# A graph kernel counts its edges two strips at a time, and does three jobs earlier than it did

## The chip, the cores and the metric

The kernel runs on one core of a Trainium2 chip. Its engines are TensorE (PE), VectorE (DVE), ScalarE (ACT), GpSimd (POOL) and SyncE (SP), which only issues transfers; each has its own stream of instructions, and they wait for each other on semaphores. The metric is the device time of one execution in microseconds (us); less is better.

## The reference

A graph of 3125 nodes with 32 features and 53125 directed edges (`src`, `dst`, a type of 86 and a weight). Two layers, each followed by a residual addition and a layer norm. Cut to what matters:

```python
# layer 0, for every edge e
msg   = einsum('eb,ebo->eo', w_comp[etype], einsum('ei,bio->ebo', h[src], weight))
x_hat = h[src] @ A1_w.T + A1_b
y_hat = h[dst] @ A2_w.T + A2_b + rel_emb[etype]
a     = tanh(relu(sum(x_hat * y_hat, -1) / sqrt(32)))
nei   = segment_sum(a[:, None] * msg, dst)
last_e = segment_max(arange(E), dst)              # the last edge of each node
curr  = h[src[last_e]] @ self_loop_weight
x1    = layernorm(h + relu(where(in_deg > 0, nei + curr, 0)))
# layer 1
out   = layernorm(x1 + segment_sum(weight[:, None] * (x1[dst] - x1[src]), src))
```

## The kernel before

The edges are padded to 416 chunks of 128. In SBUF they lie as 104 rows of 512 (partition p holds the four chunks 4p to 4p+3). The work has four parts.

**The preparation** does two things at once. *The sort* orders all edges by destination. It is a bitonic sort of 16 rounds on VectorE: each pass is one minimum (L1083) and one maximum (L1084) over 128x256. Rounds 1 to 9 (45 passes) stay inside a partition. Rounds 10 to 16 need the other direction too, so TensorE turns the keys (`turn_keys`, L725: four transposes into `sort_ps`) twice per round. That makes 14 turns and 91 more passes, and VectorE opens with L1109 after an even turn and with L1116 after an odd one. *The count* finds how many edges each node has, and in which chunk its last edge lies. Node n is written as row n // 25 and slot n % 25. For each of the 104 rows of edges, TensorE forms distances between the edges' rows and slots and all possible ones (`measure`: L698 with 512 columns, L699 with 200, both with 28 partitions of features `feat_m`, from seven features of four chunks), ScalarE turns them into one-hots with a Relu (`sharpen`, L895, 128x712 into `hots`), and TensorE multiplies the one-hots (`tally`, L709, four matmuls of 50 columns) into `cnt_ps`. TensorE's stream holds everything in one order: 26 rows of counting, then the first turn, then 2 to 9 rows between the turns (`shares`). Seven products of node features with the weights (`multiply`: L733 and L735 each, copied out at L900) stand ahead of the first seven turns.

**The bridge to stage one**, after the sort: VectorE adds up the counts, gets the place of each node's first edge (`start_u`) and last edge (`end_u`, L1151), then the chunk of its last edge (`last_chunk`, L1178). POOL scatters 25 blocks of rows into `fill_tab` (L623), gathers `start_rows` (L627), and starts the gathers of stage one.

**Stage one** runs over 104 groups of four chunks. POOL gathers 416 blocks (`gx`, L634) through four buffers. In each slot t of the loop VectorE does four products (`times_x`, L1199), `weigh` and `add_up` of group t-1, and `fill_y`, `add_rel`, `multiply_y` of group t+1.

**Between the stages** POOL makes three rounds of 25 indirect gathers: `rows` from `chunk_tab` by `last_chunk` (L644), `curr` from `self_tab` by `last_src` (L649), and `nei` from `scan_tab` by `end_u` (L654). VectorE's `find_last_src` stands between the first and the second: five blocks of five L1256 and three more. **Stage two** then gathers 416 blocks of `x1_tab` (L663) and scatters into PSUM with 3744 matmuls (L856).

Of the kernel before, what the change touches and what calls it, by code (L numbers as in the profile page):

```python
# [45 lines left out]
def graph_kernel(nc, x, src, dst, etype, weight, bases, w_comp, self_w, a1_w, a1_b, a2_w, a2_b, rel_emb, out):  # L46
# [20 lines left out]
    DW = W + GC * 2 * SLOTS  # L67
    assert SPAN_N % 2 == 0 and SLOTS * (HALF_SPANS + 1) <= 512
# [9 lines left out]
    feat_tab = nc.dram_tensor("feat_tab", [FEATS, H, W], BF16).ap()  # L78
# [5 lines left out]
    with ctx:  # L84
# [87 lines left out]
        sort_words = early_at[0]  # L172
# [4 lines left out]
        row_f = early([P, W])  # L177
        row_sq = early([P, W])
        slot_f = early([P, W])
        slot_sq = early([P, W])  # L180
        feat = early([P, FEATS, W], BF16)
        sort_end = early_at[0]
        feat_m = early([FEATS * GC, H, P], BF16)
        row_c = early([FEATS * GC, GC, P], BF16)
        slot_c = early([FEATS * GC, VARIANTS, GC * 2 * SLOTS], BF16)
        hots = [early([P, DW], BF16) for i in range(2)]
        key = [early([P, W]) for i in range(2)]
        key_i = early([P, W], I32)
        high_half = early([P, W // 2])
# [17 lines left out]
        cnt_a = early([P, SLOTS])  # L207
# [11 lines left out]
        span_no = early([P, SPAN_N, SLOTS])  # L219
        last_f = early([P, SLOTS])  # L220
        cq_i = early([FEATS * GC, 2], I32)
        cq_f = early([FEATS * GC, 2])
        coef = early([FEATS * GC, 8])
        m_id = early([FEATS * GC, GC])
        m_mask = early([FEATS * GC, GC])
        line_f = early([FEATS * GC, P])
        line_sq = early([FEATS * GC, P])
        line_hi = early([FEATS * GC, P], BF16)
        line_lo = early([FEATS * GC, P])
        line = early([FEATS * GC, P])  # L230
        line_s = early([FEATS * GC, SLOTS])
        span_w_i = early([FEATS * GC, SPANS], I32)

# [11 lines left out]
        span_f = after([P, 2, HALF_SPANS * SLOTS])  # L245
# [6 lines left out]
        keyed = late([P, SLOTS, P])  # L252
# [31 lines left out]
        dist = [ps[:, 2 * i:2 * i + 2, :].rearrange("p a c -> p (a c)")[:, 0:DW] for i in range(2)]  # L284
        cnt_ps = ps[:, 4:6, :]
        sort_ps = ps[:, 6, :]
        prod_ps = ps[:, 7, :]
# [30 lines left out]
        row_f_ready = sem("row_f_ready")  # L318
        row_sq_ready = sem("row_sq_ready")
        hi_ready = sem("hi_ready")  # L320
        pool = sem("pool")
# [3 lines left out]
        feat_loaded = sem("feat_loaded")  # L325
# [4 lines left out]
        idx_ready = sem("idx_ready")  # L330
# [88 lines left out]
        def slots(eng, slot, first, last):  # L419
# [11 lines left out]
            peeled(range(first, 4))  # L431
            with eng.Fori(1, GROUPS // 4 - 1) as i:
# [12 lines left out]
        TURNS = len(sides) - 1  # L445

        table = "(r s) f -> r s f"

        @block.sync
        def _(sp):  # L450
            def load_edges(tile, ap, s):
                sp.dma_start(tile[0:96, :], ap[0:96 * W].rearrange("(p w) -> p w", w=W)).then_inc(s, 16)
                sp.dma_start(tile[96:FULL, :], ap[96 * W:FULL * W].rearrange("(p w) -> p w", w=W)).then_inc(s, 16)
                sp.dma_start(tile[FULL:FULL + 1, 0:TAIL], ap[FULL * W:E].rearrange("(p w) -> p w", p=1)).then_inc(s, 16)

            sp.wait_ge(edges_padded, 1)
            load_edges(dst_n, dst, dst_loaded)
            sp.wait_ge(edges_padded, 2)
            load_edges(src_n, src, src_loaded)
            sp.wait_ge(edges_padded, 3)  # L460
            load_edges(typ_n, etype, typ_loaded)
            sp.wait_ge(edges_padded, 4)
            load_edges(wgt_n, weight, wgt_loaded)
# [4 lines left out]


            sp.wait_ge(feat_ready, 2)  # L470
            sp.wait_ge(act_feat, 2)
            sp.dma_start(feat_tab.rearrange("k p w -> p k w"), feat[0:H, :, :]).then_inc(feat_stored, 16)
            sp.wait_ge(feat_stored, 16)
            for k in range(FEATS):
                sp.dma_start(feat_m[k * GC:(k + 1) * GC, :, :], feat_tab[k].rearrange("p (m l) -> m p l", m=GC)
                             ).then_inc(feat_loaded, 16)
# [84 lines left out]
        def _(po):  # L561
            g = nc.gpsimd
            small = dict(allow_small_or_imprecise_dtypes=True)
            done = [0]

            def link(ins):

                done[0] += 1
                ins.then_inc(pool, 1)
                po.wait_ge(pool, done[0])  # L570

            g.iota(ident_i[:, :], [[1, P]], base=0, channel_multiplier=-1).then_inc(pool_const, 1)
            g.iota(h_i[:, :], [[1, P]], base=0, channel_multiplier=0).then_inc(pool_const, 1)
            g.iota(p_i[:, :], [[0, 1]], base=0, channel_multiplier=1).then_inc(pool_const, 1)
# [5 lines left out]
            g.iota(rep_i[:, :, :], [[1, NB], [0, D]], base=0, channel_multiplier=-1).then_inc(pool_const, 1)  # L580
            po.wait_ge(dst_loaded, 48)
            g.tensor_scalar(high_i[:, :], dst_n[:, :], 16, None, ALU.add).then_inc(high_ready, 1)
            po.wait_ge(src_loaded, 48)
            link(g.tensor_scalar(low_i[:, :], src_n[:, :], P, None, ALU.mult))
            po.wait_ge(typ_loaded, 48)
            g.tensor_tensor(low_i[:, :], low_i[:, :], typ_n[:, :], ALU.add).then_inc(low_ready, 1)
            po.wait_ge(row_ready, 1)
            g.tensor_scalar(row_f[:, :], row_i[:, :], -ROW0, None, ALU.add).then_inc(row_f_ready, 1)
            g.tensor_copy(chunk_n[:, :, 0:P], dst_n[:, :].rearrange("p (m l) -> p m l", m=GC)).then_inc(nat_ready, 1)
            po.wait_ge(row_f_ready, 1)  # L590
            po.wait_ge(nat_ready, 1)
            link(g.tensor_scalar(slot_sq[:, :], row_f[:, :], -float(SLOTS), -float(SLOTS * ROW0 + SLOT0), ALU.mult, ALU.add))
            link(g.tensor_tensor(slot_f[:, :].rearrange("p (m l) -> p m l", m=GC),
                                 slot_sq[:, :].rearrange("p (m l) -> p m l", m=GC), chunk_n[:, :, 0:P], ALU.add))
            g.tensor_copy(feat[:, 6, :], slot_f[:, :])
            g.tensor_tensor(feat[:, 5, :], slot_f[:, :], slot_f[:, :], ALU.mult)
            g.memset(feat[:, 3:5, :], 1.0).then_inc(feat_ready, 1)
            po.wait_ge(hi_ready, 1)
            g.tensor_tensor(feat[:, 1, :], row_sq[:, :], feat[:, 0, :], ALU.subtract).then_inc(feat_ready, 1)
            g.tensor_copy(src_nf[:, :], src_n[:, :]).then_inc(nat_ready, 1)  # L600
# [7 lines left out]
            g.iota(span_no[:, :, :], [[SPANS, SPAN_N], [0, SLOTS]], base=0, channel_multiplier=0, **small  # L608
                   ).then_inc(pool_const, 1)
# [60 lines left out]
        def _(pe):  # L670
# [13 lines left out]
            for ps_b, cols in ((2, lambda m: chunk_n[0:H, m, 0:P]), (3, lambda m: src_nf[0:H, m * P:(m + 1) * P]),  # L684
                               (0, lambda m: wgt_n[0:H, m * P:(m + 1) * P])):
                for m in range(GC):
                    last = te.transpose(ps[:, ps_b, m * H:(m + 1) * H], cols(m), ident[0:H, 0:H])
# [26 lines left out]
            def count(first, last):  # L714
# [4 lines left out]
                if last == H:  # L719
                    tally(H - 1)  # L720
# [689 lines left out]
```

## Time and profile before

| | |
|---|---|
| median of 3 runs | 1490.01 us (1486.11 to 1490.11) |
| the profiled execution | 1480.42 us, its span 1478.6 us |
| preparation and fills, up to the gather of `start_rows` | 237.96 us |
| stage one: gathers begin, last one issued | 239.28 us, 780.95 us |
| the three rounds of 25 gathers: first and last issued | 782.20 us, 878.43 us |
| stage two: gathers begin | 887.02 us |

A row of the timeline gives the start, the duration, the engine, the line and the operation, output before input with partitions x elements. The time in square brackets is the idle time of the engine ahead of it and what ended it. SPq is SyncE issuing transfers. The profiled execution is 9.6 us shorter than the median of the runs.

### The profile page before, as it was taken

How to read it: one execution, taken by the hardware profiler on the slowest of the kernel's cores; microseconds unless marked ns; L12 is line 12 of the kernel's file. 1: busy time of each engine (PE TensorE's matmuls, PEld its weight loads, DVE VectorE, ACT ScalarE, POOL GpSimd, SP SyncE). 2: the span in 40 equal slices, each digit the busy share in tenths (PEclk: the TensorE clock that was granted, in tenths of full speed). 3: DMA queues.
4: the chain of work that ended last, by engine and by line, in shares of the span. 5: the costliest groups of instructions: out<-in, count | busy, mean ns of one | idle time of the engine just before them, and what ended most of it. 6: DMA issues, size and time to landing. Idle time of an engine off the chain costs nothing.

```text
span 1478.6 us, 34342 instructions
## 1 busy us (share of the span) xinstructions
PE 1117.8 (76%) x11241; PEld 679.4 (46%) x11241; DVE 1040.8 (70%) x2640; ACT 825.6 (56%) x1482; POOL 952.1 (64%) x968
## 2 busy tenths in 40 slices
PE   1499842988898888888887006888888888888885
PEld 0133311444444444444443004666666666666663
DVE  9636861777777777777777445777777767776776
ACT  1345531555555555555553006777777777777773
POOL 5000037777777777777777767777777777777772
PEclk9999999999999999999998557999999999999998
DMA  2622034555555555555555111111111111111110
GB/s 60 217 41 34 1 67 93 104 108 107 107 103 103 105 102 103 101 103 101 103 106 120 21 23 13 13 13 13 12 13 13 13 12 13 13 13 12 13 13 15
DMA packets 214121, 86.58 MB, mean 59 GB/s; under 512 B 188357, under 2 KB 204712, under 8 KB 213961
## 3 DMA queue, kind: packets, MB, share of 16 engines
q0 software_dynamic: 36912, 45.90, 17.9%
q1 hardware_dynamic: 176887, 39.90, 13.6%
q10 hardware_dynamic: 290, 0.41, 0.1%
q8 instruction: 13, 0.21, 0.1%
q14 instruction: 19, 0.16, 0.0%
HBM read 67.01 MB, written 19.13 MB: 58 GB/s over the span
## 4 chain that ended last, share of the span: by engine, by line
POOL 38%; PE 24%; issue 20%; DVE 17%; DVEq 1%; DMA 1%; ACT 0%; POOLq 0%
POOL gx L663 29%; PE ps L781 8%; PE ps L771 3%; PE ps L789 3%; DVE yT L1204 3%; DVE sumT L1226 3%; PE ps L698 3%; DVE yr L1210 2%; DVE prod L1215 2%; POOL arena L649 2%; POOL fill_tab L623 2%; POOL arena L644 2%; POOL arena L654 2%; PE ps L765 1%; PE ps L709 1%
## 5 line engine op out<-in xcount | busy, mean ns | idle before, releaser
L856 PE MATMUL ps<-arena 128*128 128x272 bf16 (+2 forms) x3744 | 478.1, 287 | 177.4 <-DVE arena L1326 177.3
L663 POOL DMA_INDIRECT gx<-x_tab,idx_dst x416 | 432.9, 1041 | 139.7 <-issue 132.1
L856 PEld LDWEIGHTS ps<-arena 128*128 128x128 bf16 x3744 | 357.2, 98 | 298.9 <-DVE arena L1326 212.6
L634 POOL DMA_INDIRECT gx<-src_tab,sidx x416 | 397.7, 956 | 145.2 <-issue 107.1
L1326 DVE TENSOR_TENSOR arena<-arena 128x1020 bf16<-128x1020 bf16 x416 | 283.7, 683 | 0.0
L1199 DVE TENSOR_TENSOR z<-ps,xsT 128x512 f32<-128x512 f32 x416 | 275.0, 682 | 10.2 <-issue 6.6
L973 ACT ACTIVATE arena<-iota_k,arena 128x384 bf16<-128x384 f32 x416 | 230.1, 600 | 8.6 <-PE ps L856 8.6
L976 ACT ACTIVATE arena<-arena,ones 128x1536 bf16<-128x1536 bf16 x104 | 163.9, 1576 | 3.4
L623 POOL DMA_INDIRECT fill_tab<-arena,start_u x25 | 25.1, 1002 | 179.5 <-DVE end_u L1151 172.2
L1343 DVE TENSOR_TENSOR arena<-gx,w_all 128x136 f32<-128x136 f32 x104 | 31.2, 300 | 154.4 <-DMA gx<-x_tab,idx_dst 154.4
L765 PE MATMUL ps<-compT,rep 48*128 48x512 bf16 x416 | 130.9, 396 | 0.0
L781 PE MATMUL ps<-z,base_w 128*32 128x128 f32 x3328 | 121.8, 290 | 5.4 <-DVE z L1199 1.2
L934 ACT ACTIVATE attT<-ps 128x128 f32<-128x128 f32 x104 | 28.9, 278 | 170.2 <-PE ps L771 170.2
L895 ACT ACTIVATE arena<-ps 128x712 bf16<-128x712 f32 x104 | 79.3, 764 | 71.7 <-PE ps L699 71.7
L1335 DVE TENSOR_SCALAR arena<-iota_lx,arena 128x340 bf16<-128x340 bf16 x416 | 108.5, 303 | 0.0
L1220 DVE SCALAR_TENSOR_TENSOR valT<-attT,ps 128x128 f32<-128x128 f32 x104 | 29.9, 287 | 111.4 <-PE ps L781 111.4
L781 PEld LDWEIGHTS ps<-z,base_w 128*32 128x32 f32 x3328 | 93.6, 115 | 29.2 <-issue 16.2
L967 ACT ACTIVATE arena<-arena 128x136 bf16<-128x136 f32 x104 | 32.8, 316 | 124.8 <-DVE arena L1343 124.8
L915 ACT ACTIVATE type_hot<-types_b,type_neg 86x512 bf16<-86x512 bf16 x104 | 74.3, 714 | 46.4 <-DMA types_b<-type_tab 46.4
L771 PE MATMUL ps<-prod,block_ones 128*128 128x128 f32 x208 | 51.3, 329 | 56.7 <-DVE prod L1215 56.7
L698 PE MATMUL ps<-arena 28*128 28x512 bf16 x104 | 62.6, 602 | 26.9 <-issue 26.9
L939 ACT ACTIVATE sum_rows<-ps 128x128 f32<-128x128 f32 x104 | 28.9, 278 | 88.2 <-PE ps L821 86.8
(243 smaller groups left out, 1395.4 us busy)
## 6 DMA issues: line engine op xcount, KB each, us to landing
types_b<-type_tab SPq DMA_DIRECT2D x104, 86.0 KB
fill_tab<-arena SPq DMA_DIRECT2D x8, 832.0 KB, 10.1
gx<-src_tab,sidx POOLq DMA_INDIRECT x416
fill<-fill_tab SPq DMA_DIRECT2D x104, 64.0 KB, 2.0
scan_tab<-sum_rows SPq DMA_DIRECT2D x104, 64.0 KB
gx<-x_tab,idx_dst POOLq DMA_INDIRECT x416
keep_all<-keep_tab SPq DMA_DIRECT2D x4, 768.0 KB, 15.4
src_tab<-x_sb SPq DMA_DIRECT2D x4, 400.0 KB, 10.5
```

The costliest lines, as they stand in the source:

```text
L634: g.indirect_dma_start(gx[b][:, c % STREAMS, :], None, src_tab, bass.IndirectOffsetOnAxis(sidx[:, c:c + 1], 0)).then_inc(gathered[b], 16)
L663: g.indirect_dma_start(g1[b][:, c % GC, :], None, x1_tab, bass.IndirectOffsetOnAxis(idx_dst[:, c:c + 1], 0)).then_inc(gathered1[b], 16)
L698: te.matmul(d[:, 0:W], feat_m[:, p, :], row_c[:, :, :].rearrange("k m j -> k (m j)"), start=True, stop=True)
L765: te.matmul(rep_ps[:, k, :], rep[:, k * P:(k + 1) * P], compT[b][:, :], start=True, stop=True).then_inc(rep_ready, 1)
L771: te.matmul(score_ps, block_ones[:, :], prod[b][:, :], start=True, stop=True).then_inc(score_ready, 1)
L781: m = te.matmul(msg_ps[j * D:(j + 1) * D, :], base_w[:, k, :], z[b][:, k, j * P:(j + 1) * P], start=(k == 0), stop=(k == KT - 1))
L856: m = te.matmul(sums[h], row_hot[b][:, j, h * P:(h + 1) * P], spread[b][:, j, a, 0:cols], start=False, stop=True, skip_group_check=True)
L973: m = sc.activation(row_hot[b][:, j, :], iota_k[:, :], ACT.Abs, bias=neg_k[:, bass.ds(t * GC + j, 1)])
L976: sc.activation(row_hot[b][:, :, :], row_hot[b][:, :, :], ACT.Relu, bias=ones[:, 0:1], scale=-1.0).then_inc(hot_ready1, 1)
L1199: v.tensor_tensor(z[b][:, k, :], rep_ps[:, k, :], xsT[b][:, :], ALU.mult).then_inc(z_ready, 1)
L1326: v.tensor_tensor(spread[b][:, j, :, :].rearrange("p a (l f) -> p a l f", f=LW), slot_hot[b][:, j, :].rearrange("p (l f) -> p l f", f=LW). ...
L1335: m = v.tensor_scalar(slot_hot[b][:, j, :], iota_lx[:, :, :].rearrange("p l f -> p (l f)"), lo_all[:, bass.ds(t * GC + j, 1)], None, ALU.i ...
```

## The change

Two rows of edges are now counted in one step: rows i and i + 52. Their features lie on partitions 0 to 27 and 32 to 59 of `feat_m`, so the two 512-column matmuls use different strips of 32 rows of the array; one matmul over all 60 partitions gives both sets of slot distances (400 columns); one Relu covers 128x1424; eight matmuls of 50 columns tally. `hots` has three buffers instead of two, and a step's tally comes two steps later. The features are stored in another layout and loaded by four transfers with long runs (before: seven, of 256-byte pieces); they are computed on VectorE and ScalarE ahead of the sort, not on POOL. The seven products stand ahead of all counting. Signs, small constants and splits move from before or after the sort into its turns. The sums of the counts, the node places and the chunks of the last edges are computed in front of turns 10, 11 and 12 of 0 to 14. On POOL the `rows` round moves from behind stage one to a place ahead of it, right behind the fills; `find_last_src` moves into VectorE's slots 4, 8, 12, 16 and 20 of stage one.

The core of the diff:

```diff
-            def measure(p):
-                need(pe, hot_ready, p - 1)
-                d = dist[p % 2]
-                te.matmul(d[:, 0:W], feat_m[:, p, :], row_c[:, :, :].rearrange("k m j -> k (m j)"), start=True, stop=True)
-                te.matmul(d[:, W:DW], feat_m[:, p, :], slot_c[:, p % VARIANTS, :], start=True, stop=True
+            def measure(i):
+                pe.wait_ge(feat_loaded[0 if i < FIRST_FEATS else 1], 16 * 2)
+                need(pe, hot_ready, i - 1)
+                for h in range(2):
+                    te.matmul(dist[i % 2][:, h * W:(h + 1) * W], feat_m[h * UP:h * UP + KP, i, :],
+                              row_c[h * UP:h * UP + KP, :, :].rearrange("k m j -> k (m j)"), start=True, stop=True)
+                te.matmul(dist[i % 2][:, 2 * W:DW], feat_m[:, i, :], slot_c[:, i % VARIANTS, :], start=True, stop=True
                           ).then_inc(dist_ready, 1)
+                if i >= 2:
+                    tally(i - 2, 0)
+                    tally(i - 2, 1)
...
-            shares = [26] + [n for k in range(6) for n in (2 + k // 2, 7)]
-            shares += [9, H - sum(shares) - 9]
+            shares = [22, 1, 5, 1, 5, 2, 5, 3, 5]
+            shares += [HH - sum(shares)]
...
+            for i in range(HH):
+                act.wait_ge(dist_ready, i + 1)
+                need(act, hot_used, i - 2)
+                sc.activation(hots[i % 3], dist[i % 2], ACT.Relu).then_inc(hot_ready, 1)
...
+            between = {0: make_signs, 1: make_rest, 2: split_small, 3: make_rep, PLACE: total_counts, PLACE + 1: place_nodes,
+                       PLACE + 2: find_last_chunk}
...
-            ve.wait_ge(keep_in, 16 * 2 * STREAMS)
-            slots(ve, slot, -1, GROUPS + 1)
...
+            ve.wait_ge(keep_in, 16 * 2 * STREAMS)
+            slots(ve, slot, -1, GROUPS + 1, 24, {4 * q + 4: lambda q=q: find_last_src(q) for q in range(QS)})
```

What the engines now have in a row, at three places. First TensorE around the first turn of the keys. Before (L698 and L699 measure, L709 tally, L733 and L735 the product, L725 the turn):

```order
L698 MATMUL ps<-arena 128x512
L699 MATMUL ps<-arena 128x200
L709 MATMUL ps<-arena 128x2x25 x4
L733 MATMUL ps<-arena 128x384
L735 MATMUL ps<-arena 128x384
L725 MATMUL ps<-ident,arena 128x128 x4
L698 MATMUL ps<-arena 128x512
```

In the changed kernel (L700 and L702 measure, L690 tally, L719 the turn):

```order
L700 MATMUL ps<-arena 128x512 x2
L702 MATMUL ps<-arena 128x400
L690 MATMUL ps<-arena 128x2x25 x8
L719 MATMUL ps<-ident,arena 128x128 x4
L700 MATMUL ps<-arena 128x512 x2
L702 MATMUL ps<-arena 128x400
L690 MATMUL ps<-arena 128x2x25 x8
L719 MATMUL ps<-ident,arena 128x128 x4
```

The product is gone from in front of the turn, and one step of two rows stands between the first two turns.

Second, VectorE in the changed kernel ahead of turn 11, with the last pass of round 15's first half (L1131, L1132), the node places (L1106 to L1114) and the opening of the next half (L1168). Before, these nine rows stood behind the whole sort, as L1143 to L1151.

```order
L1131 TENSOR_TENSOR arena<-arena 128x256
L1132 TENSOR_TENSOR arena<-arena 128x256
L1106 COPY arena<-ps 128x1
L1107 TENSOR_SCALAR arena<-arena 128x25
L1108 TENSOR_TENSOR arena<-arena 128x25
...
L1112 CAST start_u<-arena 128x25
L1113 TENSOR_SCALAR arena<-arena 128x25
L1114 CAST end_u<-arena 128x25
L1168 COPY arena<-ps 128x256
```

The places are found with four turns of the sort (11 to 14) still to come.

Third, POOL's transfers, all of them. Before:

```order
L623 DMA fill_tab<-arena,start_u 56448x32 x25
L627 DMA arena<-dst_tab,arena 104x32
L634 DMA gx<-src_tab,sidx 128x160 x416
L644 DMA arena<-chunk_tab,last_chunk 128x256 x25
L649 DMA arena<-self_tab,arena 128x32 x25
```

In the changed kernel:

```order
L608 DMA fill_tab<-arena,start_u 56448x32 x25
L614 DMA arena<-chunk_tab,last_chunk 128x256 x25
L618 DMA arena<-dst_tab,arena 104x32
L625 DMA gx<-src_tab,sidx 128x160 x416
L635 DMA arena<-self_tab,arena 128x32 x25
```

The 25 gathers of `rows` have changed sides with the 416 of stage one; nothing was added or dropped.

## Rows read from the trace of the kernel before

**Rows 1.** The page: the span.

```profile
span 1478.6 us, 34342 instructions
```

**Rows 2.** Waits, 0 to 230 us: who waits, for whom, us, times, longest.

```profile
POOL fill_tab L623 <- DVE end_u L1151: 172.2, 1, 172.2
...
DVE arena L1109 <- PE ps L725: 37.6, 7, 25.7
...
DVE arena L1116 <- PE ps L725: 19.4, 7, 4.6
```

**Rows 3.** Timeline, first 58 us: start us, us, engine, line, operation.

```profile
10.73 1.73 PE L678 MATMUL ps<-ident,x_sb 128*128 128x128 f32 x7 [10.73 <-DMA x_sb<-in_x_dram]
...
20.72 0.74 DVE L1083 TENSOR_TENSOR arena<-arena 128x256 f32<-128x256 f32 x1
...
31.99 19.62 SPq L475 DMA_DIRECT2D arena<-feat_tab  x7
...
57.52 0.58 PE L698 MATMUL ps<-arena 28*128 28x512 bf16 x1 [26.92 <-issue]
```

**Rows 4.** Timeline of one counting step: PE and ACT.

```profile
60.38 0.60 PE L698 MATMUL ps<-arena 28*128 28x512 bf16 x1
...
60.78 0.37 PE L699 MATMUL ps<-arena 28*128 28x200 bf16 x1
...
61.08 0.35 PE L709 MATMUL ps<-arena 128*128 128x50 bf16 x4
61.19 0.76 ACT L895 ACTIVATE arena<-ps 128x712 bf16<-128x712 f32 x1 [0.22 <-PE ps L699]
...
61.36 0.60 PE L698 MATMUL ps<-arena 28*128 28x512 bf16 x1
```

**Rows 5.** Timeline around the first turn of the keys.

```profile
82.94 1.63 PE L733 MATMUL ps<-arena 128*128 128x384 f32 x2
...
84.50 1.64 PE L735 MATMUL ps<-arena 1*128 1x384 f32 x2
...
86.18 0.49 ACT L900 ACTIVATE arena<-ps 128x384 f32<-128x384 f32 x1 [2.55 <-PE ps L735]
...
87.22 0.69 DVE L1109 TENSOR_TENSOR arena<-ps,arena 128x512 f32<-128x512 f32 x1 [25.73 <-PE ps L725]
```

**Rows 6.** Timeline: a turn at which DVE comes last, and the sort's end.

```profile
180.16 1.11 PE L725 MATMUL ps<-ident,arena 128*128 128x128 f32 x4 [0.75 <-DVE arena L1084]
...
181.31 0.69 DVE L1109 TENSOR_TENSOR arena<-ps,arena 128x512 f32<-128x512 f32 x1 [1.21 <-PE ps L725]
...
198.72 0.43 DVE L1127 TENSOR_SCALAR arena<-arena 104x512 int32<-104x512 int32 x1
```

**Rows 7.** Timeline of POOL and DVE from the node places on.

```profile
204.14 0.18 DVE L1151 CAST end_u<-arena 128x25 uint32<-128x25 f32 x1
...
205.29 1.21 POOL L623 DMA_INDIRECT fill_tab<-arena,start_u  x1 [172.23 <-DVE end_u L1151]
...
237.96 1.01 POOL L627 DMA_INDIRECT arena<-dst_tab,arena  x1 [0.31 <-issue]
```

**Rows 8.** Timeline of POOL after the last gather of stage one.

```profile
782.20 0.95 POOL L644 DMA_INDIRECT arena<-chunk_tab,last_chunk  x1 [0.30 <-issue]
...
814.68 0.94 POOL L649 DMA_INDIRECT arena<-self_tab,arena  x1 [0.30 <-issue]
```

**Rows 9.** Timeline of DVE at the end of stage one.

```profile
803.03 0.29 DVE L1220 SCALAR_TENSOR_TENSOR valT<-attT,ps 128x128 f32<-128x128 f32 x1 [1.01 <-PE ps L781]
...
806.92 1.37 DVE L1256 SCALAR_TENSOR_TENSOR arena<-arena,node_id 128x128 f32<-128x128 f32 x5
...
809.54 1.39 DVE L1256 SCALAR_TENSOR_TENSOR arena<-arena,node_id 128x128 f32<-128x128 f32 x5
```

**Rows 10.** Two lines of 512-column bf16 matmuls: ns min/median/max.

```profile
L698 PE MATMUL ps<-arena x104: 580/602/626, 57.5 to 198.9; 28*128 28x512 bf16 x104
...
L765 PE MATMUL ps<-compT,rep x416: 376/386/631, 251.5 to 803.1; 48*128 48x512 bf16 x139
```

More of the change, by code:

```diff
@@ L324, in graph_kernel @@
         feat_stored = sem("feat_stored")
-        feat_loaded = sem("feat_loaded")
+        feat_cleared = sem("feat_cleared")
+        feat_loaded = [sem(f"feat_loaded{i}") for i in range(2)]
         x_turned = sem("x_turned")
@@ L417, in pairs, with slots @@
                     step(2 * i + b, b)
-        def slots(eng, slot, first, last):
+        def slots(eng, slot, first, last, head=4, extra={}):
             def at(t, i, u):
@@ L714, in count @@
-            def count(first, last):
-                for p in range(first, last):
-                    measure(p)
-                    if p > 0:
-                        tally(p - 1)
-                if last == H:
-                    tally(H - 1)
+            for j in range(NT):
+                ns = min(4, SLOTS - 4 * j)
+                into = ps[:, 2 + j % 4, 0:ns * TABW]
+                need(pe, products_copied, j - 3)
+                te.matmul(into, xT[0:ns * D, j, :], prod_w[0:ns * D, 0:ns, :].rearrange("p s c -> p (s c)"),
+                          start=True, stop=False)
+                te.matmul(into, one_row[:, :], bias_row[:, 0:ns, :].rearrange("p s c -> p (s c)"),
+                          start=False, stop=True).then_inc(products_ready, 1)
@@ new lines, in _, with tally @@
+            te.matmul(cnt_ps[:, 0:512], zeros[:, :], zrow[:, :], start=True, stop=True)
+            pe.wait_ge(products_copied, NT)
+            pe.wait_ge(count_const, 1)
+            def tally(i, h):
+                span = i // VARIANTS
+                first, step = (span, HALF_SPANS - span) if h == 0 else (HALF_SPANS, span + 1)
+                into = cnt_ps[:, first * SLOTS:(first + 2 * step) * SLOTS].rearrange("p (a s) -> p a s", a=2)[:, :, 0:SLOTS]
+                hot = hots[i % 3]
+                if h == 0:
+                    pe.wait_ge(hot_ready, i + 1)
+                for m in range(GC):
+                    at = W * 2 + h * SW + m * 2 * SLOTS
+                    last = te.matmul(into, hot[:, h * W + m * P:h * W + (m + 1) * P],
+                                     hot[:, at:at + 2 * SLOTS].rearrange("p (a s) -> p a s", a=2),
+                                     start=False, stop=True, skip_group_check=True)
+                if h == 1:
+                    last.then_inc(hot_used, 1)
@@ L722, in turn_keys @@
+            def count(first, last):
+                for i in range(first, last):
+                    measure(i)
+                if last == HH:
+                    for i in (HH - 2, HH - 1):
+                        tally(i, 0)
+                        tally(i, 1)
             def turn_keys(n):
```

492 lines of the change are left out of this document (234 added, 258 removed).

## The prediction, made before the changed kernel had run

> **What bounds the kernel now.** I read the waits of the first 230 us first, because all but two of the edits lie there. They name two losers [rows 2]. POOL stands idle for 172.2 us until VectorE has the node places, and VectorE waits 37.6 + 19.4 = 57.0 us for turned keys, 25.7 us of it at the first turn. The timeline then says why. TensorE begins to count at 57.5 us, when the features have come back through DRAM [rows 3], and has 26 rows and one product ahead of the first turn; so VectorE, ready at 87.22 - 25.73 = 61.5 us, goes on at 87.2 [rows 5]. From there to the sort's end at 198.7 it takes 111.5 us [rows 5, 6], of which 57.0 - 25.7 = 31.3 are waits and 80.2 are passes. A turn at which VectorE comes last costs it 1.2 us of waiting [rows 6], so 13 turns need only 15.6 of the 31.3.
>
> After the sort the counts are added up, the places are ready at 204.3 us, and then POOL issues without a break: 25 fills from 205.29 to 237.96 (32.7 us), then `start_rows` and stage one [rows 7]. Between the stages it is POOL again: the `rows` round takes 814.68 - 782.20 = 32.5 us, directly behind the last gather of stage one, and `curr` directly behind it [rows 8]. So the ends that count are: when the places are ready, and how many indirect transfers POOL has on each side of stage one.
>
> **One counting step.** Today a row costs 61.36 - 60.38 = 0.98 us, as a ring [rows 4]: Relu 0.76, 0.11 until the tally, four tallies 0.28, then the next measure with 0.81 until its Relu can start; two rows in flight, 1.96 / 2 = 0.98. In the new step the Relu covers 1424 columns instead of 712. From 384 columns at 0.49 us [rows 5] and 712 at 0.76 I get 0.82 ns per column, so 1.36 us. TensorE's part by today's spacings [rows 4]: one 512-column strip 0.40 if both strips run together, 400 columns 0.33 (at the same 0.78 ns per column: 0.31), eight tallies 0.56, together 1.3 us. The third `hots` buffer takes the tally out of the ring. ScalarE therefore sets the step: c = 1.36 us, where two rows take 1.96 now. Below, the bound is today's 0.76 for a Relu if its length were fixed; above, today's 1.96. That two strips of rows run side by side is shown by no row of this case; if they don't, TensorE sets 1.36 + 0.40 = 1.76. I take the first, with less than certainty.
>
> Here the Trainium skill speaks for and against. TensorE: Matmul & The Clock Gate (Part 3) says that matmuls whose operands lie in different groups of 32 rows start about 4 ns apart, which would make the strips free. TensorEngine Tiling (Key Properties) says that a change of the tiling mode, not just of the tile, drains the engine, and the new step goes through three groupings (32, 64, 128 rows). The trace's measure to tally to measure passes two such changes inside 0.98 us and every part of the ring is accounted for above, so by the row a drain is under a tenth of a microsecond and by the rule it may reach a matmul's latency; what that would give is the last rival.
>
> **When the places are ready.** The chain, in us:
> - Products. The transposes of x start at 10.7 [rows 3] and last 1.7; ScalarE copies them only after it has issued the weight loads, which wait for VectorE to build the sort key: about 15.2, my estimate. One product costs 84.50 - 82.94 = 1.56 for its first matmul and as much for its second, 3.1 together [rows 5]; six and a quarter of them take 19.5. Counting starts at about 35.4 instead of 57.5. The features no longer matter: stored some 17 us earlier by my estimate, and read back in four long-run loads instead of seven that took until 57.5 [rows 3].
> - First turn. One measure (1.0), 20 steps of 1.36 (27.2), a last measure and tally (1.3), the turn (1.2): VectorE goes on at 66.1 instead of 87.2. It is itself ready at about 60: it starts the passes near 22 (20.7 before [rows 3]) and loses less to POOL, whose arithmetic has gone. `make_signs` (about 3.5 us) and `make_rest` lie in this wait and the next.
> - On to the places. Of the 80.2 us of passes, turns 11, 12 and 13 head 7.6 + 6.3 + 7.6 = 21.4 (a pass is 0.79, from 80.2 less 14 openings over 91); 58.8 remain, plus 11 turns' waits less the first (10 x 1.2 = 12), plus 1.9 for the place arithmetic: 72.8. The shares of 1 to 5 steps fit VectorE's stretches (5 x 1.36 + 1.1 against 7.6) but for the last ones, 1.5 us late. Sum: 66.1 + 72.8 + 1.5 = 140.4, instead of 204.3.
>
> **POOL from there.** 1.0 until the first fill, 32.7 fills, 32.5 for the `rows` round now in front: the gather of `start_rows` at 206.5 instead of 237.96 [rows 7, 8], a gain of 31.5 us. VectorE ends the sort at 66.1 + 80.2 + 15.6 and about 4 for places and chunks exposed at turns 11 and 12, near 166, and has `sidx` and the cuts by about 175: 30 us of cover. So the sort, bound until now, is not what comes last any more; the 32.5 us of `rows` gathers are.
>
> **Between the stages** the same round is gone: -32.5 us. `curr` then starts right behind stage one and ends later than the last sums are stored, so `nei` meets no new wait, and VectorE's constants (done some 11 us after its last slot) stay ahead of the first `nei` block.
>
> **What the change adds.** `find_last_src` is 809.54 - 806.92 = 2.62 us [rows 9], five times, now inside stage one. There VectorE is on the ring: `weigh` waits 1.01 us for the messages [rows 9] and everything else is packed. A block of 2.62 in front of the slot uses up the 1.01 and delays the ring by 1.6; nothing gives it back, because POOL's pace is hardly faster than the ring's. I take 5 x 1.6 = 8 us, rounded up to 8.5 for the semaphore links; bounds 0 (hidden) and 13.1 (all of it).
>
> **Sum.** -31.5 - 32.5 + 8.5 = -55.5 us on a span of 1478.6 [rows 1], so 1423 of span and 1425 for the profiled execution. That execution (1480.42) was 9.6 below the median of the runs, so the median to expect is 1490.0 - 55.5 = **1434.5**. The likeliest case with its own errors is 1427 to 1443. Anything under 0.3% (4.5 us) could not be told from no change.
>
> **The rivals.**
> - *The strips run one after the other*: c = 1.76. The first turn comes 8 us later, five steps (8.8 + 1.1) no longer fit into 7.6, and the stretches lose another 7: **1450**. For it: no row shows strips of rows together. Against it: nothing but the layout. Chance 0.15.
> - *The blocks in stage one are absorbed* because POOL, not the ring, sets the pace in the early slots: -8.5, **1426**. POOL issues for nearly all of the 543 us from 239.28 to 782.20, 5.2 us per group, so it is close. Chance 0.12.
> - *The products go faster*. 512 columns take 602 ns in the count and 386 in stage one, where the first ones take up to 631 [rows 10]: the count runs at the slow level and stage one at the fast one of 1.2 and 2.4 GHz, although the granted clock reads 1.00. If 20 us of dense products bring the fast level, counting starts some 10 us earlier and the first turn is set by VectorE, at 61: **1429**. Chance 0.12. The Trainium skill (TensorE: Matmul & The Clock Gate, Part 1) says that sustained matmul activity releases the throttle; the dense count stretch here did not show that, by its durations.
> - *The early part gains only half*: the front of VectorE's stream, transfers or POOL slow each other, places near 155 to 165: 1450 to 1460. Chance 0.08.
> - *Slower.* The `rows` round is only moved: it costs in front what it saves behind. What remains is the gain at the places, less 8.5. That turns to a loss if the places come later than 204.3 - 8.5 = 195.8, which needs a step of about 2.4 us. One mechanism could do it: each of the three regroupings of the array exposes a matmul's latency (0.37 for L699 [rows 4]) and the strips run in series: 0.40 + 0.40 + 0.33 + 0.56 + 3 x 0.37 = 2.8 us, places at 214, **1508**. Today's ring leaves no room for such a cost. Chance 0.03.
> - *No change*, by mixtures of these: 0.02.
>
> **How the numbers follow.** The main case has 0.48. Faster by over 0.3%: 0.95; within: 0.02; slower: 0.03. The range 1420 to 1455 takes in the strips in series, the absorbed blocks together with the faster products, and most of the half gain.
>
> **What would show it.** The changed profile should have a Relu of about 1.36 us back to back with less than 0.1 idle; L702 0.4 us behind the first L700; counting from about 35; the first L1159 at about 66; `end_u` at about 140; the first fill at 141 and `start_rows` at about 206, with no wait of POOL for VectorE between fills and gathers; five gaps of 1.6 us in the first 24 slots; and `curr` directly behind the last gather of stage one. I would be wrong if the step is over 1.5 us, if products hold up the count beyond 40, if fills issued beside the sort take much more than 1.3 us each, or if POOL meets a wait for the sort.

## The result, and the profile after

The changed kernel takes 1450.25 us, the median of 4 runs (1445.35 to 1454.22), against 1488.7 for the kernel before in the same comparison: ratio 0.974, 95% interval 0.971 to 0.978. It is faster by 38.4 us, where 55.5 were forecast. The profiled executions differ by 35.3 us of span, 1443.3 against 1478.6 [rows 1]:

```profile
span 1443.3 us, 34020 instructions
```

The account is cut where GpSimd goes from one kind of transfer to the next. Its timeline after the change (start us, us, engine, line, operation, idle before) answers to [rows 7, 8]:

```profile
150.53 1.22 POOL L608 DMA_INDIRECT fill_tab<-arena,start_u  x1 [129.97 <-DVE end_u L1114]
...
183.24 0.99 POOL L614 DMA_INDIRECT arena<-chunk_tab,last_chunk  x1 [0.30 <-issue]
...
214.56 0.99 POOL L618 DMA_INDIRECT arena<-dst_tab,arena  x1 [0.30 <-issue]
...
777.62 1.07 POOL L635 DMA_INDIRECT arena<-self_tab,arena  x1 [0.31 <-issue]
...
851.35 0.94 POOL L649 DMA_INDIRECT gx<-x_tab,idx_dst  x1 [8.20 <-DMA x_tab<-arena]
```

One more row of before is needed, its first gather of stage two:

```profile
887.02 0.94 POOL L663 DMA_INDIRECT gx<-x_tab,idx_dst  x1 [7.64 <-DMA x_tab<-arena]
```

| stretch | before, us | after, us | measured | forecast |
|---|---|---|---|---|
| up to the gather of `start_rows` | 237.96 | 214.56 | -23.4 | -31.5 |
| from there past the last gather of stage one | 544.24 | 563.06 | +18.8 | +8.5 |
| from there to the first gather of stage two | 104.82 | 73.73 | -31.1 | -32.5 |
| stage two and the end | 591.58 | 591.95 | +0.4 | 0 |
| sum | 1478.6 | 1443.3 | -35.3 | -55.5 |

So two terms are off: 8.1 us in the early part and 10.3 in stage one. A third, between the stages, is off by 1.4.

**The counting step.** TensorE from one step to the next, and a Relu of ScalarE, which answer to [rows 4]:

```profile
70.52 0.61 PE L700 MATMUL ps<-arena 28*128 28x512 bf16 x2
...
71.06 0.51 PE L702 MATMUL ps<-arena 60*128 60x400 bf16 x1
...
71.50 0.53 PE L690 MATMUL ps<-arena 128*128 128x50 bf16 x8
...
71.96 0.60 PE L700 MATMUL ps<-arena 28*128 28x512 bf16 x2
...
76.84 1.36 ACT L888 ACTIVATE arena<-ps 128x1424 bf16<-128x1424 f32 x1 [1.00 <-PE ps L702]
```

The two matmuls of 512 columns take 0.61 us together, as long as one took before. The Relu is the 1.36 us of the forecast. But the step is 71.96 - 70.52 = 1.44 us: the spacings 0.54 + 0.44 + 0.46 leave no gap, and TensorE sets it, not ScalarE.

**The front.** VectorE's first constants, GpSimd's work beside them, and what follows from it on TensorE and VectorE:

```profile
8.52 0.14 DVE L1005 TENSOR_SCALAR arena<-arena 60x1 int32<-60x1 int32 x1
...
8.65 4.51 DVE L1007 TENSOR_SCALAR arena<-arena 60x24 int32<-60x24 int32 x1
8.72 4.43 DVE L1008 TENSOR_SCALAR arena<-arena 60x1 int32<-60x1 int32 x1
13.19 0.15 DVE L1009 TENSOR_SCALAR arena<-arena 128x1 f32<-128x1 int32 x1
13.27 2.70 DVE L1010 CAST arena<-arena 60x2 f32<-60x2 int32 x1
```

```profile
7.20 5.92 POOL L583 MEMSET arena<- 60x6656 bf16 x1
...
13.83 1.48 POOL L586 MEMSET arena<- 128x1664 f32 x1
...
23.18 1.62 PE L673 MATMUL ps<-arena 128*128 128x384 f32 x2 [9.93 <-ACT arena L878]
...
43.41 0.61 PE L700 MATMUL ps<-arena 28*128 28x512 bf16 x2
...
75.94 0.69 DVE L1159 TENSOR_TENSOR arena<-ps,arena 128x512 f32<-128x512 f32 x1 [8.01 <-PE ps L719]
```

Two operations on a handful of elements take 4.5 us and end 0.04 us after GpSimd's clear of `feat_m` (7.20 + 5.92 = 13.12). Their neighbours L1005 and L1009 take 0.14 and 0.15, L1005 beside the same clear, but the conversion `L1010` behind them takes 2.70. The sort key comes late, ScalarE's weight transfers wait for the padding that VectorE writes behind it, its copies of the turned features stand behind them, and the products start at 23.2 instead of 15.2. From there the forecast's chain holds within 2 us (forecasts in brackets): the count 20.2 us later at 43.4 (35.4), the first turn at 75.9 (66.1), the first fill at 150.5 (141.4).

**Stage one.** TensorE and VectorE around one of the five blocks of `find_last_src`:

```profile
259.56 1.44 DVE L1260 SCALAR_TENSOR_TENSOR arena<-arena,node_id 128x128 f32<-128x128 f32 x5
261.04 0.82 DVE L1263 TENSOR_REDUCE arena<-arena 128x5 f32<-128x640 f32 x1
```

```profile
260.64 1.08 PE L777 MATMUL ps<-z,base_w 128*32 128x128 f32 x32
...
263.86 0.30 PE L817 MATMUL ps<-ident,sumT 128*128 128x128 f32 x1 [0.70 <-DVE valT L1228]
...
264.62 0.62 PE L808 MATMUL ps<-type_hot,comp_p 86*48 86x512 bf16 x1
...
266.37 0.79 PE L767 MATMUL ps<-prod,block_ones 128*128 128x128 f32 x2 [1.13 <-DVE prod L1223]
266.96 1.06 PE L785 MATMUL ps<-ident,gx 128*128 128x128 f32 x4
267.95 1.94 PE L777 MATMUL ps<-z,base_w 128*32 128x128 f32 x32
```

Behind the block TensorE waits twice, 0.70 and 1.13 us. `L808`, between the two waits, already takes 0.62 us instead of the usual 0.40, and then the same 32 matmuls take 1.94 us instead of 1.08: TensorE runs at 1.2 instead of 2.4 GHz until about 271. A table by stretches shows it over the whole region (columns: PE, PEld, DVE, ACT, POOL busy us with instructions, granted clock, DMA share, GB/s), after and then before:

```profile
256.00:372.00 116.00, 102.23 (x1244) 55.41 (x1237) 89.73 (x212) 54.49 (x114) 75.58 (x80) 0.84 0.50 92
```

```profile
256.00:372.00 116.00, 103.61 (x1412) 55.50 (x1415) 89.34 (x196) 61.69 (x130) 87.95 (x93) 0.99 0.57 107
```

As busy as before, TensorE gets through 1244 matmuls instead of 1412. (The matmul records of a trace can lack a few per cent; this difference is 12%.) I call "the first 25 slots" the time from the first matmul with `comp_p` (one per group) to the 26th: 226.14 to 373.99 after, 147.9 us, and 248.47 to 379.91 before, 131.4.

### The profile page after: what moved, and what is told of

Read it like the earlier page. It is cut to its first block, busy times and chain, and to the rows that moved or that the text cites. A ratio compares the mean times of both kernels' runs of the same rounds, so it can differ in the third digit from the quotient of the medians.

```text
span 1443.3 us, 34020 instructions
## 1 busy us (share of the span) xinstructions
PE 1105.7 (77%) x11188; PEld 684.5 (47%) x11188; DVE 1046.6 (73%) x2639; ACT 817.8 (57%) x1429; POOL 948.1 (66%) x960
## 4 chain that ended last, share of the span: by engine, by line
POOL 37%; PE 21%; DVE 20%; issue 18%; DMA 1%; DVEq 1%; ACT 0%; ACTq 0%; POOLq 0%; SPq 0%
POOL gx L649 30%; PE ps L777 8%; DVE sumT L1234 3%; DVE yT L1212 3%; PE ps L785 3%; PE ps L767 3%; DVE z L1207 3%; DVE yr L1218 2%; DVE prod L1223 2%; POOL fill_tab L608 2%; POOL arena L640 2%; POOL arena L635 2%; DVE arena L1131 2%; POOL arena L614 2%; PE ps L761 2%
## 5 line engine op out<-in xcount | busy, mean ns | idle before, releaser
L1349 DVE TENSOR_TENSOR arena<-gx,w_all 128x136 f32<-128x136 f32 x104 | 31.3, 301 | 157.6 <-DMA gx<-x_tab,idx_dst 157.6
L777 PE MATMUL ps<-z,base_w 128*32 128x128 f32 x3328 | 131.9, 307 | 4.5 <-DVE z L1207 0.9
L777 PEld LDWEIGHTS ps<-z,base_w 128*32 128x32 f32 x3328 | 100.2, 122 | 30.6 <-issue 18.6
L888 ACT ACTIVATE arena<-ps 128x1424 bf16<-128x1424 f32 x52 | 70.4, 1357 | 18.4 <-PE ps L702 15.0
L808 PE MATMUL ps<-type_hot,comp_p 86*48 86x512 bf16 x104 | 42.1, 405 | 48.9 <-ACT type_hot L900 48.9
```

Source lines behind the costliest of these rows:

```text
L777: m = te.matmul(msg_ps[j * D:(j + 1) * D, :], base_w[:, k, :], z[b][:, k, j * P:(j + 1) * P], start=(k == 0), stop=(k == KT - 1))
```

## The experiments

Each kernel has a ratio to the kernel before, run beside it on the same chip. The table has three groups of four, for which the kernel before had medians of 1484.2, 1487.8 and 1482.8; ratios compare across groups, times only within one.

| kernel | us | ratio, interval | first fill | first 25 slots |
|---|---|---|---|---|
| changed, again | 1451.9 | 0.978, 0.973-0.982 | 149.6 | 156.0 |
| small clear | 1449.2 | 0.976, 0.973-0.979 | 146.1 | 147.1 |
| blocks behind stage one | 1457.2 | 0.982, 0.979-0.984 | 150.4 | 133.8 |
| the same, 24 slots written out | 1457.8 | 0.981, 0.979-0.984 | 149.7 | 139.1 |
| spread pieces | 1434.6 | 0.964, 0.962-0.966 | 149.6 | 132.8 |
| early reorder | 1443.2 | 0.970, 0.968-0.972 | 142.6 | 154.4 |
| spread pieces + early reorder | 1425.5 | 0.959, 0.956-0.961 | 142.5 | 137.2 |
| blocks 40 slots later | 1451.4 | 0.977, 0.974-0.979 | 150.4 | 136.1 |
| rows and blocks behind | 1449.8 | 0.978, 0.975-0.980 | 150.3 | 129.6 |
| the same + early reorder | 1440.6 | 0.971, 0.968-0.973 | 142.5 | 133.1 |
| pieces between slots | 1425.5 | 0.962, 0.959-0.965 | 149.9 | 130.8 |
| both halves on one strip | 1488.1 | 1.004, 1.001-1.006 | 167.6 | 154.0 |

### What makes the front late

**Small clear.**

```diff
+            sp.dma_start(feat_m[KP:UP, :, :].rearrange("p i j -> p (i j)").rearrange("p (a w) -> p a w", w=512),
+                         zrow[0:(UP - KP) * HH * P // 512, :]).then_inc(feat_cleared, 16)
...
-            g.memset(feat_m[:, :, :], 0.0).then_inc(feat_cleared, 1)
```

> The changed kernel, but GpSimd's clear of feat_m (60 x 6656, 5.92 us) is gone: only its four unused partitions are cleared, by one DMA from a zeroed tile. Theory A (the two constant operations of VectorE that took 4.51 and 4.43 us beside that clear, and the conversion of 2.70 us behind them, were held up by GpSimd's writing): these take under 0.3 us, the products start at about 15 instead of 23.15, the first fill comes at about 142.5 instead of 150.5, and the time falls by 8 us, to a ratio of about 0.969. Rival B (the products wait for something else that is late, such as the parameters from memory or the weight transfers queued on ScalarE): the products start after 20 and the ratio stays at 0.974.

Half of it came. The constants still stall, now beside the other things that GpSimd writes:

```profile
8.64 3.35 DVE L1010 TENSOR_SCALAR arena<-arena 60x24 int32<-60x24 int32 x1
8.72 3.27 DVE L1011 TENSOR_SCALAR arena<-arena 60x1 int32<-60x1 int32 x1
12.03 0.15 DVE L1012 TENSOR_SCALAR arena<-arena 128x1 f32<-128x1 int32 x1
```

```profile
8.19 1.48 POOL L588 MEMSET arena<- 128x1664 f32 x1
9.62 0.23 POOL L589 IOTA arena<- 128x128 f32 x1
...
11.10 0.80 POOL L595 IOTA arena<- 128x450 f32 x1
```

They end at 12.0, with GpSimd's unbroken run of clears and iotas (11.9). So it is not that one clear alone: here a run of short clears and iotas held them as well. The products start at 18.7, the first fill comes 4.4 us sooner; the median (-0.2%) tells nothing by itself.

**Early reorder.**

```diff
+            g.memset(nothing[:, :], 0.0).then_inc(nothing_ready, 1)
+            g.iota(h_i[:, :], [[1, P]], base=0, channel_multiplier=0).then_inc(pool_const, 1)
+            g.iota(pos_key[:, :], [[KEY, P]], base=0, channel_multiplier=0, **small).then_inc(pool_const, 1)
             po.wait_ge(dst_loaded, 48)
...
-            act.wait_ge(edges_padded, 4)
-            load_edges(act, wgt_n, weight, wgt_loaded)
             act.wait_ge(x_turned, 4)
```

> The changed kernel with only its first 30 us reordered: the small clear of feat_m by a DMA; GpSimd makes the zeroed tile and two constants before the destinations arrive, and its other constants after the keys of the chunks; VectorE makes its six small constants before the destinations arrive; ScalarE copies the turned features before it issues the weights' transfers. Theory A (VectorE's constants stall beside GpSimd's writes, and ScalarE's copies stand behind a wait for them): the products start at about 15 instead of 23.2 (changed) and 18.7 (small clear alone), the first fill comes at about 142 instead of 150, and the time falls by 8 us, ratio 0.970. Rival B (the first fill is held by VectorE's sort and not by the start of the products): products start at 15 but the first fill at 148 or later, ratio 0.976.

Products at 15.30, the first fill at 142.63, ratio 0.970: as expected by theory A.

```profile
15.30 1.65 PE L675 MATMUL ps<-arena 128*128 128x384 f32 x2 [2.58 <-DVE arena L1027]
```

The two figures of the forecast, 15.2 and 141.4, are thus what the chain gives once its front is free. Made ahead of GpSimd's long run, the two held operations take 0.30 and 0.14 us here, and the conversion 0.15. The reorder moves work on GpSimd, VectorE and ScalarE at once and keeps the small clear; how the last 3.4 us (18.7 to 15.3) divide between the moves was not tried.

### What stage one loses

**Blocks behind stage one, and the same with written-out slots.**

```diff
-            slots(ve, slot, -1, GROUPS + 1, 24, {4 * q + 4: lambda q=q: find_last_src(q) for q in range(QS)})
+            slots(ve, slot, -1, GROUPS + 1)
+            for q in range(QS):
+                find_last_src(q)
```

> The changed kernel with the five find_last_src blocks put back behind stage one; the gather of rows stays ahead of it. Theory C (each block makes TensorE wait, and TensorE's granted clock falls after it, so the five cost 16 to 17 us in the first 25 slots and not the 8.5 of the prediction): the first 25 slots take 131 to 133 us instead of 147.9 with a granted clock near 1.00 there, stage one shortens by 13 to 17 us, and behind it nothing is added, since the blocks lie beside GpSimd's other gathers except for the wait of the first: the first block is 3 us late for its gather. Ratio about 0.965. Rival D (the clock falls in that stretch whatever VectorE does, because stage one starts sooner or because of how that execution went): stage one shortens by 5 us at most, ratio 0.972.

> As the one with find_last_src behind stage one, but VectorE's first 24 slots stay written out one by one, as the change has them, without the blocks between. Theory C (the blocks): the same time as that one within 0.3%. Rival E (VectorE's written-out slots are themselves what costs): the first 25 slots stay at 140 us or more and the time stays with the changed kernel, ratio 0.974.

> The changed kernel again, beside the others. Theory C (blocks pull the clock down): ratio 0.974 again, with the first 25 slots over 143 us in this execution too. Rival D (chance of one execution): the first 25 slots come out near 140 us, which is 131.4 and the 8.5 of the prediction.

The first 25 slots fall to 133.8 and 139.1 us; the changed kernel again takes 156.0. (The 139.1 holds three slow slots at the very start, 7.4, 7.8 and 6.6 us, where nothing of the blocks is.) The start differs from one execution to the next, so one pair of traces does not give the size. Over all traces of this document but that on one strip, the four with the blocks in these slots (changed, again, small clear, early reorder) take 147.1 to 156.0 us (mean 151.4), and the eight changed kernels without them 129.6 to 139.1 (mean 134.1). The blocks therefore cost about 17 us, not 8.5. Nor is it the written-out code: from the seventh of these matmuls to the 26th, behind the uneven start, the two kernels above take 102.0 and 102.2 us, and those with blocks 113.6 to 121.4. The total did not follow, and the expected ratio of 0.965 failed: both kernels are slower than the changed one. I had missed that `curr` needs the first block.

```profile
761.67 0.95 POOL L625 DMA_INDIRECT gx<-src_tab,sidx  x1 [0.30 <-issue]
789.27 1.06 POOL L635 DMA_INDIRECT arena<-self_tab,arena  x1 [26.65 <-DVE arena L1265]
```

GpSimd is nearly five groups ahead of VectorE at the end of stage one, so it waits 26.65 us for a block behind it; before the change the `rows` round filled just this time.

**Blocks 40 slots later** (`4 * q + 44`, 64 slots written out).

> The changed kernel with the same five blocks of find_last_src forty slots later (after slots 44 to 60 instead of 4 to 20). Theory C (the blocks pull the clock down where they stand): the granted clock is near 1.00 in the first 25 slots (131 to 134 us) and falls in slots 44 to 64, which lose the 14 to 20 us instead; the time is the changed kernel's within 5 us. Rival D (the start of stage one is what loses the clock): the first 25 slots stay at 145 us or more, and slots 44 to 64 lose 8.5 us as well, ratio above 0.980.

The loss moved with the blocks: slots 44 to 66 take 139.0 us instead of 121.5 before, 17.5 more; the first 25 take 136.1, and the time is unchanged. By the table of stretches, its later one against that of before:

```profile
450.00:560.00 110.00, 94.12 (x1212) 50.59 (x1203) 85.31 (x200) 53.40 (x112) 71.04 (x75) 0.90 0.50 92
```

```profile
450.00:560.00 110.00, 98.24 (x1364) 52.60 (x1362) 84.94 (x188) 59.88 (x126) 79.58 (x84) 0.97 0.54 103
```

**Spread pieces.** One comparison, or one reduce, or the last two small operations, to a slot, 35 in all:

```diff
                     times_x(*it(0), 1)
+                if piece:
+                    piece.pop()()
                 if has(-1):
                     weigh(*it(-1))
```

> The changed kernel with the 25 comparisons of find_last_src no longer in five blocks between slots, but one piece to a slot (35 pieces, slots 3 to 37), at the place inside a slot where VectorE waits for TensorE's L777 (1.0 to 1.2 us idle there). Theory C (the blocks of about 2.7 us make TensorE wait, and its granted clock falls after the wait): pieces of 0.35 to 0.8 us fit in that idle time, the first 25 slots take 131 to 134 us instead of 147 to 156, stage one shortens by about 15 us against the changed kernel, ratio about 0.966. Rival F (any work added on VectorE in stage one costs its own length, 8.5 us over all): the first 37 slots lose about 9 us against the before's, ratio about 0.972.

The time falls by 1.0 to 1.4% against the changed kernel (0.964 against 0.974 and 0.978). The same 13 us of VectorE's work cost 1.3 over the first 37 slots against before (196.1 against 194.8), with the clock back:

```profile
256.00:372.00 116.00, 102.95 (x1430) 55.37 (x1429) 96.52 (x223) 62.84 (x132) 86.44 (x91) 0.97 0.58 106
```

**Pieces between slots.** The same pieces where the blocks stood.

> The spread pieces of find_last_src, one to a slot, but put between the slots, where the blocks of the change stand, and not into VectorE's idle time inside a slot. Theory C as first put (it is the length of a block, and TensorE's wait behind it, that brings the clock down): pieces of 0.35 us do not, the first 38 slots lose 35 pieces at their own length at most, 11 us, and the ratio is 0.965 to 0.972. Rival I (any work at that place, however short, lengthens TensorE's wait for the product and brings the clock down): the first 38 slots take 220 us or more, as with the blocks, ratio 0.976.

No worse (0.962), and the first 37 slots take 194.0: the place does not matter, the length does. A piece of 0.34 us fits into VectorE's 1.0 of idle time wherever it stands, and 0.75 of it is left; rival I falls.

```profile
257.08 0.34 DVE L1266 SCALAR_TENSOR_TENSOR arena<-arena,node_id 128x128 f32<-128x128 f32 x1
...
259.37 0.29 DVE L1230 SCALAR_TENSOR_TENSOR valT<-attT,ps 128x128 f32<-128x128 f32 x1 [0.75 <-PE ps L779]
```

**Both gains.**

> Both edits together, the spread pieces and the reordered first 30 us. If they are independent, the gains add: about 23 us below the changed kernel, some 1427 us, ratio about 0.961. If the early gain is eaten later, the ratio is that of the spread pieces alone, about 0.966.

Ratio 0.959, 1425.5 us: the best ratio here. The gains add but for 3 us (0.0135 and 0.0078 apart, 0.0192 together); its first 25 slots still hold four slow ones at the start.

### Is moving the `rows` round worth anything?

**Rows and blocks behind.** GpSimd's `rows` loop is put behind `gather0`, as before, with the blocks of `find_last_src` behind stage one.

> The changed kernel with the third part of the change undone: the gather of rows by GpSimd and find_last_src on VectorE both behind stage one, as before; counting in pairs and the places found during the sort stay. Theory G (GpSimd's 25 gathers of rows cost the same 31 to 32 us wherever they stand, so moving them ahead of stage one gains nothing, and the blocks in stage one were pure loss): the gather of stage one starts 31.3 us earlier (about 184.5), its first 25 slots take 131 to 134, the rounds behind it last 105 us, and the ratio is about 0.964, the same as with the pieces spread. Rival H (the prediction's trade, 8.5 us lost in stage one and nothing else): ratio about 0.970.

> The same with the reordered first 30 us as well. Theory G: 8 to 9 us below that one, ratio about 0.958, equal to the spread pieces with the early reorder. Otherwise the two gains do not add, and it stays at 0.964.

Theory G failed: 0.978, the changed kernel's own ratio. GpSimd did start stage one at 184.9 and lost nothing in the first 25 slots (129.6), but TensorE's first group came only at 213.9, 12.2 us sooner than in the changed kernel instead of 31. ScalarE waited for the first `types_b`, which SyncE's queue issued late:

```profile
182.20 3.75 SPq L514 DMA_DIRECT2D keep_all<-keep_tab  x8
...
194.39 0.82 SPq L523 DMA_DIRECT2D fill_tab<-arena  x3
207.81 0.26 SPq L528 DMA_DIRECT2D types_b<-type_tab  x1
```

`start_rows` takes 10.8 us to land and its three short stores 13.4, beside the eight broadcasts of `keep_all` (each of the long ones 768 KB and a median of 15.5 us to landing, the last at about 206). In the changed kernel they are through when SyncE comes to this: `start_rows` lands in 3.4, and it is 2.0 us from the stores to `types_b`, although GpSimd's gathers of stage one run beside them there too.

```profile
218.04 0.82 SPq L523 DMA_DIRECT2D fill_tab<-arena  x3
220.01 0.26 SPq L528 DMA_DIRECT2D types_b<-type_tab  x1
```

So the `rows` round in front covers the landing of `keep_all`. This is read from these traces; no run took `keep_all` away. It makes the third part of the change worth 1.3 to 1.6% if `find_last_src` is cut small (0.978 against 0.964 and 0.962), and nothing as it was written. With the early reorder on top, 0.971: that gain adds here too.

### Do the strips run together?

**Both halves on one strip.**

```diff
-                    te.matmul(dist[i % 2][:, h * W:(h + 1) * W], feat_m[h * UP:h * UP + KP, i, :],
-                              row_c[h * UP:h * UP + KP, :, :].rearrange("k m j -> k (m j)"), start=True, stop=True)
+                    te.matmul(dist[i % 2][:, h * W:(h + 1) * W], feat_m[0:KP, i, :],
+                              row_c[0:KP, :, :].rearrange("k m j -> k (m j)"), start=True, stop=True)
```

> The changed kernel with the two distance products of a counting step on the same 28 rows of the array (both halves read the first half's features and lines, so the second half's counts are those of the first). Theory J (the two products on row strips 0 to 27 and 32 to 59 run at the same time: together 0.61 us, from their start to the next product 0.54): on one strip they take about 0.4 us longer, a step 1.85 us instead of 1.44, and the 52 steps end 20 us later; the time rises by as much as counting holds the first fill, 10 to 20 us. Rival K (the two never overlap, and the step is bounded by ScalarE's 1.36 us alone): the step stays at 1.44 us and the ratio at 0.976.

```profile
71.97 1.03 PE L700 MATMUL ps<-arena 28*128 28x512 bf16 x2
72.94 0.51 PE L702 MATMUL ps<-arena 60*128 60x400 bf16 x1
73.38 0.53 PE L690 MATMUL ps<-arena 128*128 128x50 bf16 x8
73.84 1.03 PE L700 MATMUL ps<-arena 28*128 28x512 bf16 x2
```

The pair takes 1.03 us instead of 0.60, the step 1.87 instead of 1.44, and the first fill comes 17.1 us later: theory J. The whole lost 38 us (1.004 against 0.978), more than the 10 to 20 expected. Of the 42.8 between the profiled spans 17.1 are this; 0.6 come between the first fill and stage one; 11.5 lie in stage one, whose first 25 slots were slow as in the repeat of the changed kernel; 17.2 lie between the stages, where GpSimd waits 17.4 for the storing of the last sums; 3.6 come back later. Why that store is slow is open: this kernel leaves out the counts of the second half, with other counts the gathers read other rows, and so the run is taken for the count alone.

## Why the prediction was right and wrong

- **The number: inside the range, in part by luck.** 1450.25 lies in 1420 to 1455, but outside the likeliest 1427 to 1443, and the upper end of the range had been put there for serial strips and a half gain; the first did not come, the second not in full. The likeliest case was missed by two costs that it did not have. One of its own signs of being wrong came true: the products held up the count beyond 40, to 43.4.
- **Direction and what bounds: right.** Places, not the sort, then GpSimd's transfers. The fills run without a break from 150.5, and GpSimd meets no wait for the sort.
- **c = 1.36: 1.44.** The Relu and the strips in parallel were right, TensorE's part was short by 0.14 us: from the strips to the product it takes 0.54 where 0.40 was taken, from the product to the tallies 0.44 where 0.33 was, and the eight tallies 0.46 where 0.56 was. From the start of counting to the first turn this is 1.8 us (43.41 to 75.94 against 35.4 to 66.1). The rule of the Trainium skill (TensorEngine Tiling (Array Packing), Key Properties) says that a change of tiling mode drains the engine; the two longer spacings stand where the mode changes, the shorter one ends at a third such change, and no run here separates a drain from the other causes.
- **Products at 15.2: 23.2. This is the first step that failed.** The forecast took VectorE's front to be as quick as before or quicker, since GpSimd's arithmetic had gone, and gave nothing for the clear of `feat_m` that had come. The 8 us pass on to the first fill, which is 9.1 late with the counting step's share. The fills and the `rows` round then take 64.0 instead of 65.2, so 8.1 are left at `start_rows`; the early reorder brings the first fill back to 142.6. The forecast's own sum, 15.2 + 19.5, gives 34.7 and not 35.4; by luck the difference fits a 512-column matmul between the products and the count, which takes 0.54.
- **"5 x 1.6, bounds 0 and 13.1": about 17, over the upper bound. This is the second.** I counted a block's own 2.62 us as the most it could cost. The block's own delay was forecast well: around the second block two slots take 5.80 and 5.93 us at the fast level instead of 5.13 each, 1.5 more. What was left out is the clock: a slot at the slow level takes 6.6 us, 1.5 more, and 11 of the first 25 spacings are over 6.3 us after, 2 before. In the six traces with blocks, TensorE waits over 1 us for VectorE 26 times from the fourth slot of stage one on, the one-strip run included, and 24 times that slot or the next is a slow one; in the traces without blocks there is no such wait. So the blocks bring the slow slots. How the wait brings the level down is not shown: in the changed kernel three runs of slow slots among the first 25 begin with no wait above 0.63.
- **-32.5 between the stages: -31.1.** The move was forecast as +32.5 in front, -32.5 behind: the transfers cost nearly the same in both places (183.24 to 214.56 is 31.3). What the forecast did not see is that the round covers `keep_all` in front and covered `find_last_src` behind.
- **The rivals.** Strips in series would have given 1450, which is what came, by other causes: the traces show the pair in 0.61 us and the one-strip kernel at 1.87 a step. (That rival's 1.76 adds a strip to ScalarE's 1.36; by TensorE's own sum it would be 1.7.) "The products go faster" failed, the first product pair takes 3.1 us. The blocks were not absorbed. The spread pieces come near that rival's 1426 (0.962 to 0.964), but by VectorE's idle time and not by GpSimd's pace, which it named. "The early part gains only half" named the right place, the front of VectorE's stream, at 0.08; the early part got three quarters of its gain.

## What to carry to other kernels

On a ring (engines that wait for each other in turn, slot after slot), work put into an engine's idle time has to be cut to the size of that idle time: 13 us in pieces of 0.2 to 0.8 cost 1.3 or nothing, in blocks of 2.6 they cost about 17. Price a new constant not only on its own engine but on what its neighbour does meanwhile. Before a round of transfers is moved, list what lands or is computed behind its back, on both sides.

## What the hardware showed unexpectedly

- VectorE's operations on 60 x 24 and 60 x 1 int32 took 4.51 and 4.43 us beside GpSimd's 5.92 us clear, and 3.35 and 3.27 beside its run of a clear and iotas, against 0.30 and 0.14 in the early reorder. The second may only have stood behind the first: `L1005` and `L1006`, one column each, took 0.14 and 0.13 just ahead of them, beside the same clear. Operations with two tensor inputs beside the same clear kept their time: `L1001` took 0.68. The Trainium skill (SBUF — State Buffer, SBUF: two separate sides) has GpSimd and VectorE share one pair of ports under an exclusive lock, which concerns VectorE's two-port modes, and its operations with two inputs only when GpSimd's reads; by that rule, the trace agrees: `L1001` is not held beside a clear, and `L1015`, two inputs, took 1.95 us where `L1014` took 0.69, when GpSimd converted at its side (17.47 and 18.03). What the runs add is that the wait of 3.35 us went past several of GpSimd's short instructions, to the end of their run.
- TensorE's level fell within a stage in which it was 88% busy (102.23 of 116 us), mostly behind waits of 1.1 to 1.4 us where 0.55 to 0.63 is the rule. Slow slots also come without any block, 9 of 78 in the rest of stage one before and 10 of 78 after. In the count the column reads 1.00, though the matmuls of 512 bf16 columns take 0.60 us there, the time of the slow level. It also reads 1.00 from 237 to 241 us, where 32 matmuls of `L777` take 1.94 us. There the level is read from the durations, not from the column:

```profile
44.00:74.00 30.00, 29.44 (x218) 11.74 (x216) 22.93 (x65) 27.97 (x21) 0.00 (x0) 1.00 0.50 72
```

- The changed kernel's runs spread more than those of the kernels without blocks: 1439.8 to 1461.2 against 1428.9 to 1437.3 for the spread pieces; with the early reorder, which keeps the blocks, they lie within 1439.8 to 1447.1. The number of slots caught by the slow level varies between the profiled executions (147.9, 156.0, 147.1, 154.4 us for the same first 25 slots of work).
